# Attention weights by one-hot lookup in a table of exponentials, in a two-layer graph network

**Trace summary.** How to read it: one execution, slowest core, us unless ns; L and a number is a source line. 1 busy time by engine, 2 the same in 40 slices (tenths; PEclk the granted TensorE clock), 3 DMA queues, 4 the chain that set the end, 5 groups by cost and what they waited for, 6 DMA issues and landing times. The chain is left out here.

```text
span 1692.1 us, 24537 instructions
## 1 busy us (share of the span) xinstructions
PE 1567.7 (93%) x7958; PEld 1127.9 (67%) x7958; DVE 1423.1 (84%) x1726; ACT 991.3 (59%) x970; POOL 542.7 (32%) x251
## 2 busy tenths in 40 slices
PE   6999997399999999999999999999999868589997
PEld 5656554277777777777777777777777656368776
DVE  4888886898898988988989988988988358988886
ACT  5989995654554564565465465465464046566674
POOL 0000000155535535535635635644640014220010
PEclk9999999699999999999999999999999989799999
DMA  7888894844344344344344344344332142489994
GB/s 266 281 290 282 276 293 132 320 142 146 107 147 149 107 142 154 107 138 157 108 138 152 113 138 152 113 136 152 115 120 70 38 150 76 147 277 342 336 361 171
DMA packets 144349, 297.90 MB, mean 176 GB/s; under 512 B 11140, under 2 KB 20740, under 8 KB 144180
## 3 DMA queue, kind: packets, MB, share of 16 engines
q1 hardware_dynamic: 137156, 290.94, 52.1%
q10 hardware_dynamic: 7152, 6.46, 1.1%
HBM read 290.90 MB, written 6.46 MB: 176 GB/s over the span
## 5 line engine op out<-in xcount | busy, mean ns | idle before, releaser
L839 PE MATMUL p_ps_gathered<-p_weighted,x_rows 128*128 128x384 f32 x2048 | 702.9, 486 | 0.9 <-DVE p_weighted L716 0.9
L557 POOL TENSOR_SCALAR p_absent<-p_stage 128x1024 bf16<-128x1024 f32 x120 | 438.3, 3652 | 472.3 <-DVE p_least L703 430.5
L716 DVE TENSOR_TENSOR p_weighted<-p_ps_att,p_adj_t 128x1536 f32<-128x1536 f32 x256 | 449.6, 1756 | 94.9 <-PE p_ps_att L829 93.7
L839 PEld LDWEIGHTS p_ps_gathered<-p_weighted,x_rows 128*128 128x128 f32 x2048 | 369.2, 190 | 204.8 <-DVE p_weighted L716 1.1
L608 ACT ACTIVATE p_att<-p_att,p_least 128x4096 f32<-128x4096 f32 x96 | 356.7, 3716 | 156.0 <-DVE p_least L703 156.0
L829 PEld LDWEIGHTS p_ps_att<-p_identity,p_att 128*128 128x128 f32 x3072 | 351.8, 142 | 104.2 <-ACT p_att L608 38.3
L829 PE MATMUL p_ps_att<-p_identity,p_att 128*128 128x128 f32 x3072 | 379.1, 274 | 37.4 <-ACT p_att L608 37.4
L703 DVE CUSTOM_DVE_ANT_0 p_att<-p_absent,p_neg_e,p_least 128x1024 f32<-128x1024 bf16 x288 | 368.7, 1280 | 25.1 <-DVE p_least L703 16.0
L302 DVE TENSOR_TENSOR p_low<-p_adj_t,p_high 128x2048 fp32r<-128x2048 f32 x64 | 146.5, 2289 | 34.4 <-PE p_ps_masks L379 32.0
L1261 DVE TENSOR_TENSOR p_low<-p_adj_t,p_high 128x2048 fp32r<-128x2048 f32 x64 | 144.8, 2288 | 29.3 <-ACT p_high L1230 29.2
L601 ACT ACTIVATE p_spare<-p_stage 128x1024 bf16<-128x1024 f32 x128 | 134.9, 1054 | 18.5 <-DMA p_stage<-in_adj 10.7
(11 more groups left out here) (120 smaller groups left out, 1360.5 us busy)
## 6 DMA issues: line engine op xcount, KB each, us to landing
p_adj_t<-in_adj_t SPq DMA_DIRECT2D x128, 1024.0 KB, 5.8
p_stage<-in_adj SPq DMA_DIRECT2D x128, 512.0 KB, 5.3
p_adj_t<-in_adj_t SPq DMA_DIRECT2D x256, 256.0 KB, 4.3
p_neg_e<-neg_scores SPq DMA_DIRECT2D x12, 512.0 KB, 12.7
p_diag<-in_diag_row ACTq DMA_DIRECT2D x8, 256.0 KB, 4.5
p_x_cols<-in_x_cols SPq DMA_DIRECT2D x1, 2048.0 KB, 10.1
neighbour_sums<-p_sums ACTq DMA_DIRECT2D x8, 256.0 KB, 4.2
edge_support<-p_support_t ACTq DMA_DIRECT2D x32, 64.0 KB, 1.5
```

What stands on the lines that cost most here:

```text
L557: nc.gpsimd.tensor_scalar(absent[:, slot, q * QUARTER:(q + 1) * QUARTER], stage[:, q], 0.0, BIG, ALU.is_le, ALU.mult).then_inc(quarter_mas ...
L716: nc.vector.tensor_tensor(weighted[:, g % 2], ps_att[g % 2][:], tile.unsqueeze(2).broadcast_to([P, GROUP, HEADS, P]), ALU.mult) \
L839: last = nc.tensor.matmul(ps_gathered[:, 0:HEADS * P], x_rows[:, c, :], weighted[:, g % 2, k].rearrange("p h r -> p (h r)"), start=c == 0, ...
```

**Starting point.**

| | TensorE | weight loads | VectorE | ScalarE | GpSimd | DMA share |
|---|---|---|---|---|---|---|
| busy, whole span of 1692.1 us | 1567.7 | 1127.9 | 1423.1 | 991.3 | 542.7 | |
| busy, 400 to 700 us | 300.0 | 217.3 | 268.4 | 163.8 | 144.8 | 0.42 |

**Computes.**

```python
def gat_head(h, node_adj, edge_adj, W, a):       # both adjacencies are adj_norm
    hW = h @ W
    hp = (node_adj > 0) @ hW;  hm = (node_adj < 0) @ hW
    e_plus = leaky_relu(concat([hp, hm], 1) @ a, 0.2)[:, 0]     # one score per column
    e_minus = leaky_relu(concat([hm, hp], 1) @ a, 0.2)[:, 0]
    att = where(edge_adj > 0, e_plus[None, :], -9e15)
    att = where(edge_adj < 0, e_minus[None, :], att)
    return softmax(att, axis=1) * edge_adj @ hW

edge_output = gru(adj_norm @ h, h, edge weights)
edge_support = sum of gat_head over 3 heads / 3
node_output = gru(edge_support, h, node weights)
x = layernorm(x + de[:, None] * edge_output + dn[:, None] * node_output)
# layer 1
A_hat = adj + eye;  d = sum(A_hat, 1) ** -0.5
x = layernorm(x + relu((d[:, None] * A_hat * d[None, :]) @ (x @ W.T)))
```

**Change tried.** The attention phase no longer works row by row. Scores are placed on a grid of 16 points per head, 120 apart. A table of 96 rows (3 heads, each 16 rows of the rounded exponential relative to a point and 16 of the rest) by 4096 columns is built once; points far below a score hold 2^110 more. For each chunk of 512 rows TensorE sums the transposed table over the neighbours, by 0/1 masks that ScalarE makes from adjacency chunks; sums over 2^109 tell which point lies too low, a small matmul turns that into one-hot rows per head, and the exponentials of 128 neighbours for 512 rows, already transposed, come from one matmul of the table (32 rows contracted per head) with the one-hot rows. VectorE multiplies three heads by 128x512 of adjacency as before, and TensorE gathers with 512 columns per head. The same sums give the denominators. The next chunk's sums run during this one. Each row half of `adj` is still read and summed by ScalarE. The loops are unrolled. The score phase also checks that the scores lie inside the grid; the flag stays in SBUF. GpSimd only clears the diagonal blocks.

```diff
+GRID = 16
+STEP = 120.0
+GRID_ROWS = HEADS * BAND
+HUGE = 2.0 ** 110
@@ score phase, final_scores, once per chunk
+                nc.vector.scalar_tensor_tensor(apart[:], scores[0:HEADS, half], 2 * MIDDLE, scores[0:HEADS, half],
+                                               ALU.add, ALU.mult).then_inc(apart_ready, 1)
+                dve.wait_ge(apart_ready, c + 1)
+                nc.vector.tensor_tensor(most[0:HEADS], most[0:HEADS], apart[:], ALU.max) ...
@@ attention phase, ScalarE
-                nc.scalar.activation(att[:, slot, h, :], att[:, slot, h, :], ACT.Exp,
-                                     bias=least[:, slot, h, QUARTERS - 1:QUARTERS], scale=-1.0,
-                                     accum_out=total[:, slot, h:h + 1]).then_inc(att_ready, 1)
+            def raise_powers(q):
+                act.wait_ge(powers_ready, q + 1)
+                nc.scalar.activation(powers[:, q], powers[:, q], ACT.Exp).then_inc(powers_raised, 1)
...
+                nc.scalar.copy(rounded[:, q % 2], powers[:, q]).then_inc(rounded_ready, 1)
+            def mask_group(n):
...
+                nc.scalar.activation(mask[:, n % MASKS], adj_t[:, n % ADJ], ACT.Sign).then_inc(masked, 1)
+            def choose(c):
+                act.wait_ge(misc_ready, misc_of_choice(c) + 1)
+                nc.scalar.activation(chosen[:, c % 2], ps_misc[0:GRID_ROWS, :], ACT.Identity,
+                                     bias=grid[:, 2:3]).then_inc(misc_taken, 1)
@@ attention phase, VectorE
-                nc.vector.tensor_tensor_reduce(
-                    out=att[:, slot, h, cut], in0=absent[:, slot, cut], in1=neg_e[:, h, cut],
...
+            def distances(q):
+                cut = slice(q * QUARTER, (q + 1) * QUARTER)
+                nc.vector.tensor_scalar(score_rows[:, cut], score_rows[:, cut], -1.0, grid[:, 0:1],
+                                        ALU.mult, ALU.add).then_inc(distance_ready, 1)
...
+                nc.vector.tensor_scalar(huge[:, q % 2], score_rows[:, cut], STEP / 2, HUGE, ALU.is_gt, ALU.mult) \
+                  .then_inc(huge_ready, 1)
+                nc.vector.tensor_scalar(powers[:, q], score_rows[:, cut], STEP / 2, None, ALU.min) \
+                  .then_inc(powers_ready, 1)
+            def finish_table(q):
...
+                nc.vector.scalar_tensor_tensor(powers[:, q], rounded[:, q % 2].bitcast(F32), grid[:, 1:2],
+                                               powers[:, q], ALU.mult, ALU.add).then_inc(split_ready, 1)
...
+                nc.vector.tensor_tensor(table[:, cut], powers[:, q], huge[:, q % 2], ALU.add) \
+                  .then_inc(table_ready, 1)
+            def weigh(m):
...
+                if m >= WEIGHTED:
+                    dve.wait_ge(gathered_part, m - WEIGHTED + 1)
+                dve.wait_ge(looked, m + 1)
+                nc.vector.tensor_tensor(weighted[:, m % WEIGHTED], ps_look[:],
+                                        adj_t[:, n % ADJ, k].unsqueeze(1).broadcast_to([P, HEADS, CHUNK]),
+                                        ALU.mult).then_inc(weighed, 1)
+            def find_above(c):
...
+                nc.vector.tensor_scalar(above[:], ps_sums[0:GRID_ROWS, :], HUGE / 2, None, ALU.is_ge) ...
+            def keep_within(c):
...
+                nc.vector.scalar_tensor_tensor(within[:], above[:], 0.5, ps_sums[0:GRID_ROWS, :],
+                                               ALU.is_lt, ALU.mult).then_inc(within_ready, 1)
+            def invert(c, h, part):
...
+                nc.vector.reciprocal(cut, cut).then_inc(inverted, 1)
+            def scale(c, h):
...
+                nc.vector.tensor_tensor(gathered[:, h], ps_gathered[h][:], inverse[:, h], ALU.mult) \
+                  .then_inc(scaled, 1)
@@ attention phase, TensorE
-                    for h in range(HEADS):
-                        last = nc.tensor.transpose(ps_att[g % 2][:, k, h, :],
-                                                   att[:, slot, h, c * P:(c + 1) * P], identity[:])
-                    last = nc.tensor.matmul(ps_gathered[:, 0:HEADS * P], x_rows[:, c, :],
-                                            weighted[:, g % 2, k].rearrange("p h r -> p (h r)"),
-                                            start=c == 0, stop=c == TILES - 1)
+            def sum_group(n):
+                c, g = divmod(n, GROUPS)
+                pe.wait_ge(masked, n + 1)
...
+                for k in range(GROUP):
+                    t = g * GROUP + k
+                    last = nc.tensor.matmul(ps_sums[0:GRID_ROWS, :], table_cols[:, t], mask[:, n % MASKS, k],
+                                            start=t == 0, stop=t == LAST)
+            def choose(c):
...
+                nc.tensor.matmul(ps_misc[0:GRID_ROWS, :], differ_bf[:], above[:], start=True, stop=True) ...
+            def look(m):
+                c, t = divmod(m, TILES)
...
+                for h in range(HEADS):
+                    rows = slice(h * BAND, (h + 1) * BAND)
+                    last = nc.tensor.matmul(ps_look[:, h], table[rows, t * P:(t + 1) * P], chosen[rows, c % 2],
+                                            start=True, stop=True)
+                last.then_inc(looked, 1)
+            def gather(m):
+                c, t = divmod(m, TILES)
+                for h in range(HEADS):
...
+                    last = nc.tensor.matmul(ps_gathered[h][:], x_rows[:, t, :], weighted[:, m % WEIGHTED, h],
+                                            start=t == 0, stop=t == LAST)
+            def denominator(c, h):
...
+                nc.tensor.matmul(ps_misc[:], spread[:, h, :], within[:], start=True, stop=True) ...
+            def project(c):
...
+                for h in range(HEADS):
+                    last = nc.tensor.matmul(ps_misc[:], w[:, h, :], gathered[:, h], start=h == 0,
+                                            stop=h == HEADS - 1)
@@ the order on TensorE
+                for n in range(GROUPS):
+                    sum_group(n)
+                choose(0)
+                look(0)
+                for m in range(CHUNKS * TILES):
+                    c, t = divmod(m, TILES)
+                    pe.wait_ge(weighed, m + 1)
+                    if t == LAST - 1 and c < CHUNKS - 1:
+                        choose(c + 1)
+                    if m < CHUNKS * TILES - 1:
+                        look(m + 1)
+                    if t % GROUP == 0 and c < CHUNKS - 1:
+                        sum_group(GROUPS * (c + 1) + t // GROUP)
+                    gather(m)
+                    if t == 2 and c:
+                        project(c - 1)
+                    if t in (7, 11, 15):
+                        denominator(c, (t - 7) // GROUP)
+                project(CHUNKS - 1)
@@ the order on VectorE
+                for m in range(CHUNKS * TILES):
+                    c, t = divmod(m, TILES)
+                    weigh(m)
+                    if 10 <= t < 10 + HEADS * ROWS:
+                        invert(c, (t - 10) // ROWS, (t - 10) % ROWS)
+                    if c < CHUNKS - 1:
+                        if t == LAST - 2:
+                            find_above(c + 1)
+                        if t == LAST - 1:
+                            keep_within(c + 1)
+                    if t == 0 and c:
+                        for h in range(HEADS):
+                            scale(c - 1, h)
```

More of the change, by code:

```diff
@@ L105, in score_phase @@
         most = sbuf("p0_most", [SELECTED, CHUNK])
-        flag = sbuf("p0_flag", [SELECTED, 1], I32)
+        limit = sbuf("p0_limit", [SELECTED, 1])
+        apart = sbuf("p0_apart", [HEADS, CHUNK])
+        reached = sbuf("p0_reached", [SELECTED, 1])
+        over = sbuf("p0_over", [SELECTED, 1])
+        ones = sbuf("p0_ones", [SELECTED, 2])
         ps_sums = [psum(f"p0_ps_sums{i}", [P, CHUNK]) for i in range(2)]
@@ new lines, in attention_phase @@
+            any_inverse = place("p1_any_inverse", [P, 2, HEADS])
+        with ExitStack() as plain:
+            _, place, _ = memory(nc, plain)
+            ps_att = [place(f"p1_ps_att{i}", [P, GROUP, P]) for i in range(2)]
+            ps_any = place("p1_ps_any", [P, CHUNK])
+            ps_support = place("p1_ps_support", [P, CHUNK])
+        grid = sbuf("p1_grid", [GRID_ROWS, 4])
+        spread = sbuf("p1_spread", [GRID_ROWS, HEADS, P])
+        differ = sbuf("p1_differ", [GRID_ROWS, GRID_ROWS])
@@ new lines, in attention_phase @@
+        differ_bf = sbuf("p1_differ_bf", [GRID_ROWS, GRID_ROWS], BF16)
+        tiny = sbuf("p1_tiny", [P, 1])
+        table = sbuf("p1_table", [GRID_ROWS, N], F32R)
+        table_cols = sbuf("p1_table_cols", [P, TILES, GRID_ROWS], F32R)
+        adj_t = sbuf("p1_adj_t", [P, ADJ, GROUP, CHUNK])
+        mask = sbuf("p1_mask", [P, MASKS, GROUP, CHUNK], F32R)
+        above = sbuf("p1_above", [GRID_ROWS, CHUNK], BF16)
+        within = sbuf("p1_within", [GRID_ROWS, CHUNK])
+        chosen = sbuf("p1_chosen", [GRID_ROWS, 2, CHUNK], F32R)
@@ L436, in attention_phase @@
+        stage = sbuf("p1_stage", [P, 2, HALF_ROW])
```

(194 more changed lines are left out.)

489 lines of the change are left out of this document (240 added, 249 removed).

**Predicted.** TensorE's columns were taken as the bound: steps of about 3.35 us, 858 us less 7, from 341 us end the loop near 1192, 156 us earlier; about 8 given back makes 1545. Predicted 1548 us, range 1520 to 1665.

**Outcome.** The edit saved 4.8% of the run time.

| | before | after |
|---|---|---|
| median us | 1694.4 (4 runs, 1692.9 to 1695.3) | 1613.2 (4 runs, 1610.6 to 1616.7) |
| ratio | | 0.9518, 95% interval 0.9502 to 0.9534 |
| profiled execution, span | 1692.1 | 1611.0 |

The change takes 4.8% off. The direction was forecast, and 1613 lies within the range 1520 to 1665, but 65 us above the time given as likeliest.

A forecast was written before the change was run, and what follows sets the result against it.

The forecast's parts named there:

- the bound: Attention loop: TensorE hardly ever idle, so its columns are the price; VectorE busy 268 of 300 us.
- gathers would keep their price: Attention loop: six fp32 passes of 512 columns again take 2.58 us per step, 661 us over 256 steps.
- the lookups run together: Attention loop: three lookups of 32 rows in different row bands start together, 0.25 to 0.3 us for three.
- step of 3.35 us: Attention loop: gathers, lookups, sum 0.23, denominators, choice and projection 0.17, and 0.1 for changes; 858 us in all.
- changes of kind: Attention loop: 0.1 us allowed in each step, the kind not specified.
- slowest case: Attention loop: lookups in sequence and 0.35 us lost at each of two fp32/fp32r changes, 4.4 us a step; slower: chance 0.05.
- the start: Before the loop: table (20 us), 8 MB of adjacency and eight masks put first lookup at 341 us, against first transpose at 323.8.
- what is given back: Score phase and end: two small VectorE operations per chunk and a longer projection cost about 8 us together.
- lookups in sequence: Attention loop: if row bands don't overlap, lookups cost 0.7 us a step and the kernel takes about 1655 us.

**Why the prediction was right in its direction and 65 us too low.**

**The main cause.** The attention loop was bound by TensorE before and is after, and it went from 1024.0 to 915.6 us. It has 256 steps in both kernels, each the work for one VectorE product of three heads. What left is the transposes, 3.89 less 2.58 us of gathers, 1.31 us per step; what came is 0.63 us for lookups and 0.20 us on average for sums. That makes 123 us over 256 steps. What lies outside these terms, denominators, projections, choices and the first step's waits, grew from 28 to 45 us by difference, so the loop gains 108. It starts 26.8 us later than before (7.1 in the score phase, 19.7 for the table and the first masks), and with 0.5 us more at the end 81 are left of the gain.

The overlap of the three lookups matters only because they are in bands. With all three in the same band of rows the kernel took 1729.8 us, 2% more than before the change, against 1613.2 with three bands, and with one lookup instead of three it took 1612.3. With the three contracting all 96 rows, one after another and in no band, it took 1631.5: most of the gain needs no overlap.

**Right: the bound.** The prediction argued that TensorE's columns are the price, so that VectorE, ScalarE and GpSimd, freed of the most work, would bring nothing by themselves, and that gathers would keep their price. VectorE's busy share in the loop fell from 0.89 to 0.60 and it waits 360 us for lookups; gathers take 2.57 us per step against a forecast of 2.58, which went by the pace of fp32 passes before, 0.84 ns a column.

**Right: the lookups run together.** This was inferred from masks in different bands of columns that started at the same time in the score phase. The Trainium skill says as much of rows, in TensorE: Matmul & The Clock Gate, Part 3: matmuls with 32 contracted rows in distinct row groups run at once, with a measured speedup of 3.07 for four. The trace and the runs agree for three that they overlap: the records of the three take 0.50 us together, and 0.96 with all in one band.

**Wrong in size: the price of changing over.** In its step of 3.35 us the prediction put 0.25 to 0.3 us on three lookups and 0.1 on "changes of kind". It doesn't say of what kind; the one change that it names is between fp32 and fp32r. Together that is about 0.37 us. They took 0.63, and 256 times 0.26 is 67 us, as much as the whole miss. The runs showed where it lies. With the three lookups contracting all 96 rows, a step was 3.27 us, the sum of 2.57 and three times 0.23: changing between fp32 and fp32r costs nothing that shows, and the prediction's 0.35 us for each such change, in its slowest case of 1810 us, has no row behind it. In bands, one lookup or three, about 0.40 us come on top: the lookup's weights aren't loaded until the gathers are nearly done. TensorEngine Tiling of the Trainium skill states, under Key Properties, that "Changing tiling mode (not just tile) drains the TensorE". It gives no time; here it is 0.40 us for a change and the change back. The forecast took from the masks that bands overlap, but not what going into bands costs, though the score phase's own records hinted at it. There fp32r matmuls start 0.23 us apart, but a group of bf16 masks in column bands starts 0.32 us after the last of them, and the second fp32r matmul behind a group 0.34 us after the first, about 0.2 us for a visit:

```profile
150.08 0.50 PE L369 MATMUL p_ps_sums<-p_high,p_x_high 128*128 128x512 f32 x1
150.42 0.39 PE L370 MATMUL p_ps_sums<-p_low,p_x_high 128*128 128x512 f32 x1
...
152.75 0.39 PE L371 MATMUL p_ps_sums<-p_high,p_x_low 128*128 128x512 f32 x1
153.07 0.39 PE L379 MATMUL p_ps_masks<-p_negative,p_u_parts 128*32 128x512 bf16 x1
```

So bands earned 0.07 us a step over lookups of the full height, 18 us in all (1631.5 against 1613.2). The prediction had 0.43 us a step at stake between overlap and none, and 1655 us for the kernel without. Within bands that difference was right, 0.46 us (1729.8 against 1613.2); what it missed is the 0.40 us under both.

**Nearly right: the start.** The first lookup was forecast at 341 us, for the table, 8 MB of adjacency and eight masks. It came at 350.7: 7.1 us of the 9.7 are the longer score phase, which the forecast counted elsewhere, and 2.6 are the start's own. The granted clock was 0.58 in the mean from 300 to 345 us, so mostly at its lower level, 1.2 GHz. It was full when the last sums ran, fell once more at the loop's first step, where TensorE was busy 0.17 us of the two from 351 to 353, and was full again by 358 us. These are the changed kernel's stretches and their lengths, with busy times and counts of TensorE, weight loads, VectorE, ScalarE and GpSimd, then granted clock, DMA share and GB/s, followed by the timeline of TensorE in the first step with sums:

```profile
345.00:350.00 5.00, 2.78 (x10) 1.25 (x9) 1.29 (x2) 4.29 (x4) 0.00 (x0) 1.00 0.01 5
351.00:353.00 2.00, 0.17 (x3) 0.00 (x0) 1.69 (x1) 2.00 (x2) 0.00 (x0) 0.54 0.00 0
353.00:358.00 5.00, 4.87 (x10) 2.57 (x11) 1.83 (x2) 3.34 (x4) 0.00 (x0) 0.50 0.00 0
358.00:359.00 1.00, 1.00 (x4) 0.38 (x2) 0.00 (x0) 1.00 (x1) 0.00 (x0) 1.00 0.00 0
```

```profile
353.13 0.80 PE L997 MATMUL p_ps_look<-p_chosen,p_table 32*128 32x512 f32 x3 [1.95 <-DVE p_weighted L855]
353.85 2.02 PE L980 MATMUL p_ps_sums<-p_mask,p_table_cols 128*96 128x512 f32 x4
355.67 3.90 PE L1006 MATMUL p_ps_gathered<-p_weighted,x_rows 128*128 128x512 f32 x6
359.50 0.50 PE L997 MATMUL p_ps_look<-p_chosen,p_table 32*128 32x512 f32 x3
```

That step took 6.37 us instead of 4.10, so the fall cost the loop some 2.3 us.

**Right in sum: what is given back.** The prediction allowed about 8 us for two small VectorE operations per chunk in the score phase and a longer projection at the end, together; it doesn't say how much for each. They came to 7.6, and nearly all of it is the first. The two VectorE operations, 0.68 us each on only three partitions, came with a score phase 7.1 us longer by the traces, and without them the kernel took 1604.3 us, 8.9 less. VectorE was busy 204 of 235 us there, but its idle time isn't slack: it lies between waits on TensorE and ScalarE, and both wait for VectorE in turn. Eight chunks at 1.4 us are 11 us of work, and most of it showed. The end cost 0.5 us: one projection of 512 columns and one copy stand there in place of a chain over TensorE, ScalarE and GpSimd.

The prediction's sum comes to 1546 us when it is redone (1694.1 less 156 and plus 8; it says 1545, and 1548 as its forecast). To it, 67 us for the lookups and their change-over, 2.6 for the start and about 2 less for the rest of the loop give 1613 to 1614, and 1613.2 was measured. So the direction and the bound were not luck; that the time fell inside the range was helped by an upper end of 1665 us, high enough for lookups in sequence (1655); no price for changing into bands stood behind it.

**What to carry to other kernels.**

Work packed into row bands had a fixed price per visit here, 0.40 us, the same for one lookup as for three: compare it with the same work over the whole array before counting the overlap. Three lookups of 0.23 us in a visit gained 0.07 us. By the same figures, which is an estimate, two or one would have lost: 0.63 us against 0.46 or 0.23. Putting more into each visit should pay, but no run here tried it. VectorE, busy for 87% of the score phase in a tight ring of waits, had no room for small operations, so short ones on few partitions should be counted in full.

**What the runs showed of the hardware.**

- Three fp32r matmuls of 32 rows and 512 columns, in different row bands and PSUM banks, took the time of one (0.50 us in the records); in one band they started 0.23 us apart (0.96 us in the records).
- Going from full-height fp32 matmuls into a band of 32 rows and back took 0.40 us per step, for one matmul or three. Going from fp32 to fp32r and back at full height (128 and 96 rows) took nothing that the step of 3.27 us has room for.
- VectorE operations on 3 partitions by 512 took 0.68 us, as those on 128 partitions did (0.69).
- Over the 2 us from 351 to 353, with TensorE busy 0.17 us, its granted clock was 0.54 in the mean; over the next 5 us, with TensorE busy 4.87 us, it was 0.50, and six fp32 gather passes took 3.90 us in the records instead of 2.84.
